# Padding rows between the loads, a narrower wait on POOL, and two expert tiles begun among the attention's last steps

## What was changed

Three things are changed. SP stores the 8 first paddings (of queue1) one by one behind loads 21 to 28, and the 8 second ones (of queue2) behind loads 63 to 70, where before all 16 stood between load 28 and load 29. POOL, ahead of sending the rows of tile j, waits for its own two small operations of tile j, where it waited for all that it had issued, those of tile j + 2 among them. And the attention's last steps on PE, ACT and DVE are written out, with the turns of tiles 0 and 1, the copies of their first weights and tile 0's first product between them; what is left of the attention's last two steps on DVE and PE moves one or two tiles. The copies of the first weights for tiles 0 to 2 thus come ahead of ACT's switch to gelu.

```diff
-        PE_STEP_AT_TILE = {0: NB + 2, 2: NB + 3}
-        DVE_STEP_AT_TILE = {0: NB + 2, 2: NB + 3}
+        PE_STEP_AT_TILE = {2: NB + 2, 4: NB + 3}
+        DVE_STEP_AT_TILE = {1: NB + 2, 3: NB + 3}
...
# SP
             for j in range(NTILE0):
                 load_rows(j)
-            sp.wait_ge(s_pad, 1)
-            sp.wait_ge(s_pad2, 1)
-            for second in (False, True):
-                for e in range(E):
-                    pad(e, second)
+                if j >= NTILE0 - E:
+                    sp.wait_ge(s_pad, 1)
+                    sp.wait_ge(s_pad2, 1)
+                    pad(j - (NTILE0 - E), False)
             sp.wait_ge(s_scat[1], SCAT * (NB - NB0))
-            sp.wait_ge(s_padd, 16 * 2 * E)
+            sp.wait_ge(s_padd, 16 * E)
             sp.wait_ge(s_tab, 2)
             for j in range(NTILE0, N1):
                 load_rows(j)
+                if j >= N1 - E:
+                    pad(j - (N1 - E), True)
             rows_written(N_UP)
             for j in range(N1, N1 + NTILE0):
                 load_rows(j)
             rows_written(N1)
+            sp.wait_ge(s_padd, 16 * 2 * E)
             for j in range(N1 + NTILE0, NTILE):
                 load_rows(j)
...
# POOL
+            carried = {}
+
             def carry(j):
...
+                carried[j] = pg.n
 
             def send_on(j):
                 slot = j % XR
                 pool.wait_ge(s_ac, j + 1)
-                pg.settle()
+                pg.settle(carried[j])
...
# PE
-            for k in range(PROLOGUE, NB + 2):
+            for k in range(PROLOGUE, NB):
                 attend_step(k, k % U, k // U, k)
-
-            pe.wait_ge(s_vs, NB)
-            pe.wait_ge(s_tab, 1)
-            pe.wait_ge(s_w2, 16 * E)
...
+            def last_steps():
+                rank(NB - 4)
+                turn_p(NB - 1)
+                pe.wait_ge(s_zs, NB)
+                ffn_step(0, 0, 0, 0)
+                attend(NB - 1)
+                pe.wait_ge(s_vs, NB)
+                ffn_step(1, 1, 0, 1)
+                rank(NB - 3)
+
+            last_steps()
+            pe.wait_ge(s_tab, 1)
+            pe.wait_ge(s_w2, 16 * E)
+            for k in range(2, NTILE + 2):
                 ffn_step(k, k % (2 * WR), k // (2 * WR), k)
...
# ACT
+            def copy_turned(k, q):
+                act.wait_ge(s_gt, k + 1)
+                wait(act, s_h, k - 1)
+                cp(xgT[:, q % 2, :], bank[q % 2][:, 0:P], bias=one_col[:]).then_inc(s_gts, 1)
+
+            def last_steps():
+                copy_p(NB - 1)
+                act.wait_ge(s_tab, 1)
+                fetch_w1(0, 0)
+                copy_turned(0, 0)
+                roots(NB - 2)
+                fetch_w1(1, 1)
+                gate(NB - 4)
+                copy_turned(1, 1)
+                fetch_w1(2, 2)
+                roots(NB - 1)
+                gate(NB - 3)
...
# DVE
-            normalise(0)
-            gate_sum(0)
-            gate_invert(0)
-            gate_second(0)
+            for j in range(2):
+                normalise(j)
+                attend_step(NB + j, (NB + j) % U, 0, NB + j)
+            for j in range(2):
+                gate_sum(j)
+                gate_invert(j)
+                gate_second(j)
             v.wait_ge(s_go, 16)
-            for k in range(NTILE + LAST + 1):
+            for k in range(1, NTILE + LAST + 1):
                 ffn_step(k)
```

More of the change, by code:

```diff
@@ L856, in ffn_step @@
                     last.then_inc(s_h, 1)
+                if known in PE_STEP_AT_TILE:
+                    step = PE_STEP_AT_TILE[known]
+                    attend_step(step, step % U, 0, step)
                 if known is None or 0 <= known - 2 < NTILE:
@@ L867, in ffn_step @@
                     last.then_inc(s_yy, 1)
-                if known in PE_STEP_AT_TILE:
-                    step = PE_STEP_AT_TILE[known]
-                    attend_step(step, step % U, 0, step)
                 if known == 7:
@@ L878, in ffn_step @@
                     pe.wait_ge(s_tab, 2)
-            for k in range(NTILE + 2):
+            def last_steps():
[11 more added lines that the diff above has]
+            for k in range(2, NTILE + 2):
                 ffn_step(k, k % (2 * WR), k // (2 * WR), k)
@@ L978, in attend_step, with gate @@
                     roots(k - 2)
[L979 to L982, removed]
+                if has[4]:
+                    gate(k - 4)
+            def gate(b):
+                act.wait_ge(s_oh, b + 1)
+                act.activation(x_all[:, of_batch(b), GE], gd[:, of_batch(b)], ACT.Exp).then_inc(s_ge, 1)
             first_steps()
-            for k in range(PROLOGUE, NB + 2):
+            for k in range(PROLOGUE, NB):
                 attend_step(k)
@@ L994, in fetch_w1 @@
                    bias=zero_col[:]).then_inc(s_w1s, 1)
-            def ffn_step(k, q, use, known):
[L997 to L1001, removed]
+            def copy_turned(k, q):
[14 more added lines that the diff above has]
+                gate(NB - 3)
+            def ffn_step(k, q, use, known):
+                if 2 <= k < NTILE:
+                    copy_turned(k, q)
+                if 1 <= k < NTILE - AHEAD:
                     fetch_w1(k + AHEAD, q + AHEAD)
@@ L1007, in ffn_step @@
                     act.activation(hs[:, s].rearrange("p h t -> p (h t)"), bank[2 + s][:], ACT.Gelu).then_inc(s_hs, 1)
-            act.wait_ge(s_tab, 1)
-            for k in range(AHEAD):
-                fetch_w1(k, k)
+            last_steps()
             act.preload_act_table_set("gelu_and_others")
```

## The program it belongs to

```python
# attention, x: (32, 256, 128)
xa = x @ (W_attn + lora_attn).T
xa = (xa - mean(xa)) * rsqrt(var(xa) + 1e-5) * bn_gamma + bn_beta   # over all tokens
q, k, v = split(xa, 3)
y = softmax(causal(q @ k.T / sqrt(128))) @ v
y = y @ W_proj.T @ (W_proj + lora_proj).T
x = layernorm(x + y)
# experts, per token
logits = ln(x) * scale + bias, times router_w.T, + router_b
top 2 of softmax(logits), their weights normalised to sum 1
expert e: gelu((ln(x) * s_e + b_e) @ w1[e].T + b1[e]) @ w2[e].T + b2[e]   # 128 -> 512 -> 128
x = layernorm(x + sum of the two weighted experts)
```

## The kernel as it stood

| | |
|---|---|
| time, median of 3 runs | 466.83 us (465.84 to 467.15) |
| profiled execution | 464.84 us, span 463.0 us |
| PE busy | 414.6 us, 90% of the span |
| ACT busy | 323.5 us, 70% |
| POOL busy | 321.0 us, 69% |
| DVE busy | 285.0 us, 62% |
| mean granted TensorE clock | 0.949 |

### Profiler output for the unedited kernel

How to read it: one execution, slowest core, us unless ns; L and a number is a source line. 1 busy time by engine, 2 the same in 40 slices (tenths; PEclk the granted TensorE clock), 3 DMA queues, 4 the chain that set the end, 5 groups by cost and what they waited for, 6 DMA issues and landing times. The chain is left out here.

```text
span 463.0 us, 14354 instructions
## 1 busy us (share of the span) xinstructions
PE 414.6 (90%) x3464; PEld 395.7 (85%) x3468; DVE 285.0 (62%) x1612; ACT 323.5 (70%) x826; POOL 321.0 (69%) x538
## 2 busy tenths in 40 slices
PE   8989899999985999960999999995999999999970
PEld 7967788999875989960999999994999999999970
DVE  2455967999996575520555555532666667666662
ACT  2137688999886677850688788883788888887830
POOL 7000577999899866666656656566888888688885
PEclk9999999999995899995899999998899999999995
DMA  9999211111124123344443333444333333333210
GB/s 233 332 405 334 61 36 38 44 45 44 38 69 107 44 60 90 100 130 146 120 118 96 90 89 90 120 121 133 104 107 104 105 106 104 100 94 105 71 36 28
DMA packets 45057, 50.90 MB, mean 110 GB/s; under 512 B 6562, under 2 KB 37026, under 8 KB 44978
## 3 DMA queue, kind: packets, MB, share of 16 engines
q1 hardware_dynamic: 36880, 30.67, 24.7%
q0 software_dynamic: 7728, 18.51, 11.9%
q10 hardware_dynamic: 370, 0.80, 0.6%
HBM read 28.23 MB, written 21.72 MB: 108 GB/s over the span
## 5 line engine op out<-in xcount | busy, mean ns | idle before, releaser
L864 PE MATMUL bank<-w2T,xT 128*128 x1136 | 153.5, 279 | 6.2 <-DVE yt L1400 6.2
L854 PE MATMUL bank<-xT 128*128 128x128 f32 x1136 | 155.3, 281 | 2.1 <-issue 2.1
L864 PEld LDWEIGHTS bank<-w2T,xT 128*128 128x128 f32 x1136 | 141.4, 196 | 6.6 <-issue 6.6
L854 PEld LDWEIGHTS bank<-xT 128*128 128x128 f32 x1136 | 142.4, 197 | 2.4 <-issue 2.4
L886 ACT ACTIVATE xT<-w1T,zero_col 128x512 f32 x142 | 102.4, 722 | 42.3 <-issue 39.6
L577 POOL DMA_INDIRECT queue<-xT,xg x71 | 71.4, 1006 | 57.8 <-POOL xT L569 34.7
L1400 DVE TENSOR_TENSOR yt<-bank,b_bc 128x128 f32<-128x128 f32 x142 | 41.4, 291 | 94.4 <-PE bank L864 66.3
L590 POOL DMA_INDIRECT out<-xT,xg x71 | 75.3, 1061 | 17.1 <-issue 17.1
L1007 ACT ACTIVATE xT<-bank 128x512 f32<-128x512 f32 x142 | 82.2, 579 | 4.3 <-PE bank L854 3.5
L886 ACT ACTIVATE xT<-bank,one_col 128x128 f32<-128x128 f32 x142 | 52.1, 367 | 34.6 <-PE bank L847 29.1
L560 POOL DMA_INDIRECT queue<-x_all x64 | 62.3, 973 | 11.5 <-issue 6.9
(11 more groups left out here) (232 smaller groups left out, 726.9 us busy)
## 6 DMA issues: line engine op xcount, KB each, us to landing
xg<-queue SPq DMA_DIRECT2D x71, 129.5 KB
xg<-queue SPq DMA_DIRECT2D x71, 67.5 KB
x_all<-x SPq DMA_DIRECT2D x16, 256.0 KB, 6.1
xT<-x_t SPq DMA_DIRECT2D x8, 512.0 KB, 10.4
w1r<-w_t SPq DMA_DIRECT2D x8, 256.0 KB, 6.4
w2T<-w_t SPq DMA_DIRECT2D x8, 256.0 KB, 11.3
queue<-xT,xg POOLq DMA_INDIRECT x71
out<-xT,xg POOLq DMA_INDIRECT x71
```

The costliest lines, as they stand in the source:

```text
L854: last = mm(bank[2 + s][:, h * P:(h + 1) * P], w1c[:, (q - 1) % WR, h * P:(h + 1) * P], xgT[:, s, :], start=True, stop=True)
L864: last = mm(bank[4 + s][:, 0:P], hs[:, s, h, :], w2T[:, bass.ds(e, 1), h, :].rearrange("p a d -> p (a d)"), start=(h == 0), stop=(h == HC ...
```

## Forecast, written ahead of the run

POOL's 2.18 us a tile bounds the first pass; once mended, PE's 1.9 us does. The second pass's first root moves from 320 to near 288 us, 32 us less: from 466.8 to about 435 us, 8 in 10 between 429 and 444.

## Measured

New time over old: 0.9562, so faster.

The changed kernel takes 446.47 us (445.38 to 447.32, 4 runs), beside 466.99 us for the kernel before: ratio 0.9562, 95% interval 0.9533 to 0.9591, so 20.5 us less. The forecast was 435 us, with 429 to 444 as its range. The profiled execution took 446.79 us, with a span of 445.1 us. Between the two profiled executions the difference is smaller, 17.9 us of span, since the one of the kernel before was a short one (464.84 us).

A forecast was written before the change was run, and what follows sets the result against it.

The forecast's parts named there:

- POOL's pace set the start of the second pass: Expert stage, first pass: POOL sends every 2.18 us against PE's 1.9 us, so its first second-pass root comes at 320.11 us.
- PE's stop of 14.6 us before tile 29: First pass: PE waits behind 17 us of padding stores on SP's queue, largely hidden beneath POOL; the change removes it.
- The last steps: End of the attention: the first product, at 146.6 us, comes about 4 us earlier among the last attention steps.
- POOL's pace: First-pass sends: idle time before a send falls from 0.81 to 0.30 us, giving 1.67 us a tile.
- The step that failed: Rest of first pass: PE at 1.9 us a tile from tile 29 near 201 us; tile 71 near 281, root near 288.
- The way to the other side: Loads from tile 29: the new order starves tables or last scatters, loads stop over 30 us, 470 us; slower 0.02.

## Afterwards

### Why the direction was right and the size was not

**The main cause of the gain: POOL's pace set the start of the second pass.** The prediction said that POOL, at 2.18 us a tile against PE's 1.9 us, was the limit of the first pass, and that PE's stop of 14.6 us before tile 29 was largely hidden beneath it. The runs show it. With the paddings moved alone, that stop went, POOL's first root of the second pass (the power of a variance with which that pass begins on POOL) stayed (320.2 us against 320.1), and the kernel took 464.73 us, 0.25% less. With POOL's wait narrowed alone the root came at 306.9 us and the kernel took 452.39 us, 2.8% or 13.4 us less: two thirds of the gain. With both it came at 304.6 us, and the kernel took 449.49 us, so with the faster POOL the moved paddings are worth 2.9 us, where alone they were worth 1.1 us. The second pass is as long in all of them: from first root to the end of the span it is 142.9 us before and 143.8 us in the changed kernel. That step of the prediction was right within 1 us.

**The last steps: about right.** Some 4 us were forecast for work begun among the attention's last steps. The change took 446.47 us with them and 449.49 us without, 3.0 us; by the ratios to the kernel before (0.9562 and 0.9650) it is 4.1 us.

**POOL's pace: mis-sized.** 1.67 us a tile was forecast, from the 0.30 us of idle time before the last sends of the pass. While POOL catches up it is 1.52 us, as the idle time falls to 0.17 us; the kernel before needed 2.16 us there, with 0.81 us of idle time. It was taken that a faster POOL can only help, and there lies the miss.

**The step that failed: the sum took PE's steady 1.9 us a tile for the rest of the first pass, once the one known stop was gone.** It put tile 71's turn at 281 us and the first root near 288 us. They came at 292.1 and 301.2 us, so the root was 13.2 us late; the time was 11.5 us above the forecast. The 11.1 us of the turn are, in the profiled execution:

| | us |
|---|---|
| new stop, tiles 15 to 19: 13.2 us instead of 7.6 | 5.6 |
| a small stop at tile 57: 3.1 us instead of 1.9 | 1.2 |
| of the 4 us taken for an earlier start, left at tile 7: 2.2 | 1.8 |
| the attention itself came later in this execution (first load of rows at 134.68 instead of 132.63 us) | 2.05 |
| not placed | 0.4 |

The root then comes 9.1 us after the turn, where 7 were taken: 2.1 us more. The second line is of the same kind as the first, as said below. The third line goes with PE's granted clock, 0.79 on average from 150 to 160 us in the changed kernel and 0.86 in the kernel before. The third and fourth lines seem to belong to this execution rather than to the change: three kernels with the same last steps, in which only POOL's sends were slowed, load their first rows at 132.5 to 132.7 us, have a granted clock of 1.00 from 150 to 160 us, and turn tile 7 at 156.3 to 157.0 us, 3.1 to 3.9 us before the 160.1 us of the kernel before.

**The cause of the largest line: POOL's sends at 1.52 us, catching up.** POOL begins its sends at 168 us, when PE is between tiles 10 and 11, and sends the backlog as fast as it can. Some 7 to 12 us later, in the three kernels that send fast from the start, PE falls behind, and ACT and DVE with it. The stop is in all three kernels with fast sends from the start, and not in the one with the paddings alone. With the first 16 sends slowed, by the old wait or by a fill of memory, it moves from tiles 15 to 19 to tiles after 29, and grows: 451.87 and 450.58 us. With every send of the first pass held to 1.80 us it is gone, and the kernel takes 439.88 us, within the predicted range that the real change missed. So holding the sends back is worth 4.8 us by the ratios and 6.6 us by the times; of the 5.8 us by which the first root of the second pass then comes earlier (295.5 against 301.2 us), 2.0 us are the fourth line above.

PE is the engine that is late. The trace also records when each semaphore (the counter by which an engine tells the others that a step is done) was raised. From 150 to 290 us PE's are raised in the median 0.01 us after the end of the matmul that raises them, and in the kernel before, in the one with the paddings moved alone and in the one with every send held to 1.80 us none is more than 0.5 us late. In the changed kernel the second product that ends at 181.34 us raises its semaphore at 185.48 us, 4.1 us late, while those of ACT, DVE and POOL stay within 0.5 us. All five kernels with sends at 1.52 us have such a stretch. The small stop at tile 57 shows the same: three sends at 257.53, 259.05 and 260.58 us, again 1.52 us apart, and PE's semaphores up to 1.3 us late at 262 us.

What the sends do to PE was not found. Each send also frees a slot, and SP loads the next tile into it, so while POOL catches up the loads come as fast as the sends; no run tells the two apart. The loads were on time, and the DMA engines' mean share was as high in the kernel without the stop. Code loading was looked at as another cause: in the changed kernel no instruction packet moved from 176 to 186 us, as the DMA queues of that stretch show,

```profile
q0 software_dynamic: 318, 0.85, 24.7%
q1 hardware_dynamic: 873, 0.42, 19.4%
```

and in the kernel with every send held to 1.80 us three moved from 182 to 186 us, while PE turned its tiles 1.90 us apart. The page "Runtime: NRT & Kernel Launch" of the Trainium skill (section "Instruction fetch mechanics") says that engines fetch their instructions by DMA in blocks, and that this is mostly hidden; the trace agrees, as these three packets cost PE no time. The ends of matmuls in the trace are modelled, so whether PE worked slowly or only its signals arrived late stays open.

**The way to the other side** (last ranks and tables starve the loads, 470 us) didn't come: tile 29 follows tile 28 after 1.90 us.

### What to carry to other kernels

Before counting the worth of a stop on the busiest engine, look for the engine whose work per tile is longer than that engine's: a stop beneath it is worth next to nothing (1.1 us of 14.6 here) until the slower one is mended, and a wait for "all that I have issued" in front of a send costs time on every tile (0.64 us here) for as long as that engine sets the pace. When an engine that was late gets faster, ask what it does while it catches up: a burst of sends can stop the engine that it has to catch up with, and sends 1.80 us apart, only a little faster than PE's 1.90 us, were worth more than sends at full speed (1.52 us). After such a change read the distance between tiles over the whole stretch, not only where the old stop was.

### What the runs showed that was not expected

- More work made the kernel faster: a fill of 128x256 words on POOL, 0.33 us, ahead of each of 71 tiles took it from 446.47 us to 439.88 us (ratios to the kernel before 0.9562 and 0.9459, with intervals that don't meet).
- The burst that began later cost more: about 10 us of lost PE time when the fast sends began at 201.5 us (tiles 31 to 36), beside 5.6 us when they began at 168 us. Why was not tested.
- Even three sends 1.52 us apart, after a pause of POOL, go with PE's semaphores being raised up to 1.3 us late (the changed kernel at 262 us).
- With each of the long stops PE's granted clock falls and costs again (a mean of 0.71 over 4 us in the changed kernel and of 0.50 to 0.64 in the four others). In the changed kernel PE was busy for 1.70 of the 4.00 us from 182 to 186 us, and the second product of 8 matmuls at 185.46 us took 2.07 us instead of 1.06. The page "TensorE: Matmul & The Clock Gate" of the Trainium skill (Part 1) ties the lower clock to PE having been idle, and the trace agrees: 1.00 up to 182 us, a mean of 0.71 from 186 to 190 us, and 1.00 again after 190 us.
